# Attention over graph edges: GpSimd adds the carried row and scales the softmax shares, in a written-out program

### What does this kernel compute?

```python
q = (x @ wq + bq).reshape(n, H, D)
k = (x @ wk + bk).reshape(n, H, D)
v = (x @ wv + bv).reshape(n, H, D)
score = jnp.einsum('ehd,egd->ehg', q[A], k[B])
ssum = jax.ops.segment_sum(score, A, num_segments=n)
score = ssum / jnp.maximum(cnt, 1.0)[:, None, None]
score = jax.nn.softmax(score, axis=-1)
out = jnp.einsum('ehg,egd->ehd', score, v).reshape(n, EMB)
out = out @ wo + bo
```

### What was edited?

GpSimd gathers and scatters with index columns of the plan itself, which takes two copies per tile from ScalarE. GpSimd also multiplies `carry` by the weight and adds ScalarE's scaled sum, so that ScalarE makes no diagonal matrix and TensorE turns the finished mean with one transpose. The shares, one operation for four tiles, go from VectorE to GpSimd. GpSimd's program is written out tile by tile in place of a loop.

```diff
-        mean, diag = st.sb("mean", [P, G, D]), st.sb("diag", [P, G, D])
+        part, mean = st.sb("part", [P, G, D]), st.sb("mean", [P, G, D])
...
                 def gather(t, u):
-                    pool.wait_ge(gidx_ready, t + 1)
                     after(pool, o_ps, t - A + 1)
                     pool.sem_inc(tick, 1)
...
+                    gather_rows(pool, hs[:, u, :], H, plan.key[:, t:t + 1], bound, got[u])
 
                 def scatter(t, u):
                     pool.wait_ge(y_done, t + 1)
-                    pool.wait_ge(sidx_ready, t + 1)
                     pool.sem_inc(tick, 1)
...
-                each_phases(pool, n, [gather, (15, scatter)], A)
+                    scatter_rows(pool, Y, y[:, u, :], plan.last[:, t:t + 1], bound, put[u])
+
+                def means(t, u):
+                    after(pool, T_ps, t - G + 1)
+                    pool.tensor_scalar(mean[:, u % G, :], carry[:], weight[:, t:t + 1], None, ALU.mult).then_inc(carry_done, 1)
+                    pool.wait_ge(carry_done, t + 1)
+                    pool.wait_ge(part_done, t + 1)
+                    pool.tensor_tensor(mean[:, u % G, :], mean[:, u % G, :], part[:, u % G, :], ALU.add).then_inc(mean_done, 1)
+
+                def shares(t, u):
+                    pool.wait_ge(inv_done, t + 1)
+                    after(pool, mix_done, t + 1 - 2 * G)
+                    pool.tensor_tensor(group(prob, u), group(expd, u), heads_each(inv, u), ALU.mult).then_inc(prob_done, G)
+
+                pool.wait_ge(weighed, 1)
+                for c in range(n + 15):
+                    if c < n:
+                        gather(c, c % A)
+                    if 2 <= c < n + 2:
+                        means(c - 2, (c - 2) % A)
+                    if c >= 15:
+                        scatter(c - 15, (c - 15) % A)
+                    if 8 <= c < n + 8 and (c - 8) % G == G - 1:
+                        shares(c - 8, (c - 8) % A)
                 all_landed(pool, put, n)
...
-                each_phases(dve, n, [(6, highest), (7, totals), (8, shares), (5, products), (11, values), (6, below),
+                each_phases(dve, n, [(6, highest), (7, totals), (5, products), (11, values), (6, below),
                                      (7, inverse), (5, scores)], A)
...
                 def means(t, u):
-                    after(act, T_ps, t - G + 1)
-                    nc.scalar.mul(mean[:, u % G, :], edges[:, bass.ds((t + 1) * D, D)], plan.inv[:, bass.ds(t, 1)])
-                    nc.scalar.mul(diag[:, u % G, :], k.ident[:], weight[:, bass.ds(t, 1)]).then_inc(mean_done, 1)
+                    after(act, mean_done, t - G + 1)
+                    nc.scalar.mul(part[:, u % G, :], edges[:, bass.ds((t + 1) * D, D)], plan.inv[:, bass.ds(t, 1)]).then_inc(part_done, 1)
...
-                each_phases(act, n, [index, (3, turn), (4, take), (6, exps), (2, means), (12, turn_mixed), (14, result),
-                                     (14, targets)], A)
+                each_phases(act, n, [(3, turn), (4, take), (6, exps), (1, means), (12, turn_mixed), (14, result)], A)
...
-                    nc.tensor.matmul(psT[v][:, 0:D], mean[:, u % G, :], k.ident[:], start=True, stop=False, skip_group_check=True)
-                    nc.tensor.matmul(psT[v][:, 0:D], carry[:], diag[:, u % G, :], start=False, stop=True, skip_group_check=True)
+                    nc.tensor.transpose(psT[v][:, 0:D], mean[:, u % G, :], k.ident[:])
                     nc.tensor.transpose(psT[v][:, D:2 * D], hs[:, u, :], k.ident[:]).then_inc(T_ps, 1)
```

More of the change, by code:

```diff
@@ L943, in attend @@
         y = st.sb("y", [P, A, D])
-        gidx, sidx = st.sb("gidx", [P, A], U32), st.sb("sidx", [P, A], U32)
-        mean, diag = st.sb("mean", [P, G, D]), st.sb("diag", [P, G, D])
+        part, mean = st.sb("part", [P, G, D]), st.sb("mean", [P, G, D])
         weight = st.sb("weight", [P, s.T])
@@ L964, in attend @@
         put = [st.sem(f"put{i}") for i in range(A)]
-        gidx_ready, sidx_ready, mean_done, T_ps, T_sb, q_ps, q_sb = (
-            st.sem(x) for x in ("gidx_ready", "sidx_ready", "mean_done", "T_ps", "T_sb", "q_ps", "q_sb"))
+        carry_done, part_done, mean_done, T_ps, T_sb, q_ps, q_sb = (
+            st.sem(x) for x in ("carry_done", "part_done", "mean_done", "T_ps", "T_sb", "q_ps", "q_sb"))
         prod_done, score_done, top_done, shift_done, exp_done, total_done, inv_done, prob_done = (
@@ L1006, in gather @@
                 def gather(t, u):
-                    pool.wait_ge(gidx_ready, t + 1)
                     after(pool, o_ps, t - A + 1)
                     pool.sem_inc(tick, 1)
-                    pool.indirect_dma_start(out=hs[:, u, :], out_offset=None, in_=H,
-                                            in_offset=bass.IndirectOffsetOnAxis(ap=gidx[:, u:u + 1], axis=0),
-                                            bounds_check=bound, oob_is_err=False).then_inc(got[u], 16)
+                    gather_rows(pool, hs[:, u, :], H, plan.key[:, t:t + 1], bound, got[u])
@@ L1014, in scatter @@
                 def scatter(t, u):
                     pool.wait_ge(y_done, t + 1)
-                    pool.wait_ge(sidx_ready, t + 1)
                     pool.sem_inc(tick, 1)
-                    pool.indirect_dma_start(out=Y, out_offset=bass.IndirectOffsetOnAxis(ap=sidx[:, u:u + 1], axis=0),
-                                            in_=y[:, u, :], in_offset=None, bounds_check=bound,
-                                            oob_is_err=False).then_inc(put[u], 16)
-                each_phases(pool, n, [gather, (15, scatter)], A)
+                    scatter_rows(pool, Y, y[:, u, :], plan.last[:, t:t + 1], bound, put[u])
@@ L1064, in inverse @@
                         nc.vector.reciprocal(heads(inv, u), heads(total, u)).then_inc(inv_done, G)
[L1066 to L1071, removed]
                 def values(t, u):
@@ L1118, in turn_mixed @@
                     nc.scalar.copy(mixedT[:, u % 2, :], psM[u % 2][:]).then_inc(m_sb, 1)
-                def targets(t, u):
-                    sent(act, put, t, u)
-                    nc.scalar.copy(sidx[:, u:u + 1], plan.last[:, bass.ds(t, 1)]).then_inc(sidx_ready, 1)
                 def result(t, u):
```

### What does the profiler show before the change?

How to read it: one execution, slowest core, us unless ns; L and a number is a source line. 1 busy time by engine, 2 the same in 40 slices (tenths; PEclk the granted TensorE clock), 3 DMA queues, 4 the chain that set the end, 5 groups by cost and what they waited for, 6 DMA issues and landing times. The chain is left out here.

```text
span 5675.7 us, 89789 instructions
## 1 busy us (share of the span) xinstructions
PE 3624.1 (64%) x16661; PEld 2233.7 (39%) x16673; DVE 4018.4 (71%) x15372; ACT 3023.4 (53%) x8931; POOL 2944.0 (52%) x2843
## 2 busy tenths in 40 slices
PE   8977533999998878999933477766400005347764
PEld 5623201999995433444421355543200001114342
DVE  7789765999997982222277677778578877848763
ACT  7815300555554544554477555555356655559752
POOL 0017676566664553222200377647777755467477
PEclk9989855999999999999955699988655556569996
DMA  7802111000004763333388788876322224332122
GB/s 267 278 19 48 40 50 43 30 30 31 30 30 106 196 168 86 92 93 90 94 291 293 260 285 279 282 236 191 125 76 76 77 69 136 99 112 68 47 81 68
DMA packets 515400, 705.30 MB, mean 124 GB/s; under 512 B 129144, under 2 KB 289066, under 8 KB 515220
## 3 DMA queue, kind: packets, MB, share of 16 engines
q1 hardware_dynamic: 422676, 555.57, 31.1%
q0 software_dynamic: 92544, 147.98, 9.2%
HBM read 389.30 MB, written 329.33 MB: 127 GB/s over the span
## 5 line engine op out<-in xcount | busy, mean ns | idle before, releaser
L1394 POOL DMA_INDIRECT edge_from_rows<-normed_stream,edge_twice x200 | 209.2, 1046 | 492.0 <-DVE edge_twice L1665 385.0
L1378 DVE SCALAR_TENSOR_TENSOR mlp_u<-mlp_psU,mlp_b,mlp_t 128x512 f32<-128x512 f32 x98 | 73.5, 750 | 532.8 <-PE mlp_psU L1345 532.8
L1363 ACT ACTIVATE mlp_g<-mlp_psG,mlp_b 128x512 f32<-128x512 f32 x392 | 269.5, 687 | 332.4 <-PE mlp_psG L1339 331.9
L1394 POOL DMA_INDIRECT mlp_attr_rows<-in_edge_attr,dst_edge x200 | 199.3, 996 | 468.9 <-DMA attr_sorted<-mlp_attr_rows 429.4
L1010 POOL DMA_INDIRECT attend_hs<-normed,attend_gidx x200 | 282.1, 1411 | 220.0 <-ACT attend_gidx L1092 187.6
L1158 PE MATMUL attend_psM<-ident,attend_prod 128*128 128x128 f32 x3200 | 390.1, 275 | 0.8 <-DVE attend_prod L1080 0.8
L1158 PEld LDWEIGHTS attend_psM<-ident,attend_prod 128*128 128x128 f32 x3200 | 382.8, 192 | 3.7 <-DVE attend_prod L1080 1.4
L2486 PE MATMUL fold_psF<-dst_through,ones 128*128 128x1 f32 x2 | 0.6, 348 | 582.8 <-PEq L141 582.8
L1339 PE MATMUL mlp_psG<-mlp_t,mlp_w 128*128 128x512 f32 x784 | 354.7, 595 | 13.9 <-ACT mlp_t L1357 13.9
L1345 PE MATMUL mlp_psU<-mlp_g,mlp_w 128*128 128x512 f32 x784 | 352.3, 592 | 0.0
L1401 POOL DMA_INDIRECT out<-fold_y,dst_last x200 | 198.5, 993 | 220.8 <-ACT fold_y L2454 164.3
(11 more groups left out here) (578 smaller groups left out, 12720.6 us busy)
## 6 DMA issues: line engine op xcount, KB each, us to landing
normed_stream<-norm_xh SPq DMA_DIRECT2D x98, 512.0 KB, 2.9
edge_xh<-normed_stream SPq DMA_DIRECT2D x196, 256.0 KB
norm_xin<-in_x SPq DMA_DIRECT2D x194, 256.0 KB, 2.9
own_rows<-edge_rows SPq DMA_DIRECT2D x50, 512.0 KB
update_xh<-own_rows SPq DMA_DIRECT2D x50, 512.0 KB, 3.9
normed<-norm_h SPq DMA_DIRECT2D x98, 256.0 KB, 2.6
attended<-norm_y SPq DMA_DIRECT2D x98, 256.0 KB, 2.7
moments_y<-attended SPq DMA_DIRECT2D x98, 256.0 KB
```

Source lines behind the costliest of these rows:

```text
L1363: nc.scalar.activation(g[:, u % 2, m, :], psG[m][:], ACT.Gelu, bias=b1[:, m:m + 1]).then_inc(G_sb, 1)
L1394: pool.indirect_dma_start(out=dst, out_offset=None, in_=table, in_offset=bass.IndirectOffsetOnAxis(ap=idx, axis=0), bounds_check=bound, oo ...
```

### How long did it take before?

| what | value |
|---|---|
| median of three runs | 5688.95 us (5684.14 to 5696.76) |
| profiled execution: its own time, its span | 5677.78 us, 5675.7 us |
| busy over the span: TensorE, VectorE, ScalarE, GpSimd | 64%, 71%, 53%, 52% |
| first and last start of the attention's query-key products | 981.4 us, 1739.6 us |
| indirect DMAs of the attention on GpSimd | 200 gathers, 282.1 us busy; 200 scatters, 218.2 us busy |

### Did it help?

The edit cost 4.8% of the run time.

The changed kernel takes 5964.78 us (5958.35 to 5969.93), the kernel before beside it 5687.53 us: a ratio of 1.0484, with a 95% interval of 1.0466 to 1.0502. It is 277 us slower. The profiled execution took 5962.27 us, with a span of 5960.6 us.

What follows compares the result with a forecast made beforehand. The prediction took GpSimd to bound the attention stage: 2.96+0.57+0.14 = 3.67 us, plus 0.72 us of waiting, 4.39 us a tile against VectorE's 3.83, so 112 us more over 200 tiles: 5800 us, range 5690 to 5940 us.

Steps and rivals of the forecast that it cites:

- That GpSimd would become the bound, and not VectorE stay it: Attention stage: GpSimd needs 4.39 us a tile against VectorE's 3.83, 112 us more in 200 tiles; slower given 0.77.
- That VectorE's two-input products hold GpSimd: Attention tiles: each of 2.25 new GpSimd operations waits 0.32 us for VectorE's two-input operation, 0.72 us a tile.
- The new operations' own time: GpSimd, per tile: scaling and add 0.283 us each, by a 128x128 select, together 0.57; shares 0.14 us.
- That gather, scatter and issue would stay at 2.96 us: GpSimd's existing work per tile: gather 1.41 us, scatter 1.09 us and issue 0.45 us, 2.96 us in all.
- That VectorE would be relieved by 20 us if GpSimd's work fitted in: Rival, attention stage: GpSimd fits into gaps, VectorE keeps pace at 3.73 us a tile, saving 20 us, 5669 us; faster 0.15.

### Why was the prediction right in direction and wrong in size?

The main cause of the loss is that GpSimd became the bound of the attention stage: between 1000 and 2000 us of the changed kernel its busy and idle times add up to all 1000 us, and practically none of the idle time is a wait for another engine. It needs 5.27 us a tile, where VectorE had set 3.83 us. Most of the 1.44 us between them is time in which VectorE's two-input products hold GpSimd's operations up: with both products turned into one-input reductions of the same length, and nothing changed on GpSimd, the kernel fell from 5964.78 to 5750.70 us. A tile then took 4.19 us. Those 214 us are what holding costs the changed kernel, on the gathers and scatters as well as on the new operations; the 62 us that stay above the kernel before are GpSimd's work without it.

**That GpSimd would become the bound, and not VectorE stay it: right.** The prediction summed GpSimd's work to 4.39 us a tile, over VectorE's 3.83.

**That VectorE's two-input products hold GpSimd: right, and near in sum for the new operations, in part by luck.** The prediction read this from one long gather and took 0.32 us, by which gathers on average outlast scatters, for each of 2.25 operations, 0.72 us a tile. Measured as the difference between the changed kernel and the one with one-input products, it is 0.38 us for the scaling (996 against 619 ns), 0.29 us for the add (747 against 453) and nothing for the shares (645 in both): 0.67 us. The size hangs on where the operations fall: with the shares put back on VectorE the scaling and the add were held for 1.17 us together, and with the shares moved ahead of the scatter for 0.42 us. The Trainium skill (SBUF — State Buffer, "Who interferes with whom") says that a VectorE instruction with two SBUF inputs contends with a GpSimd instruction that reads SBUF, and that a `tensor_reduce` doesn't on trn2; the exchange of products for reductions agrees on both counts.

**The new operations' own time: the step that failed most.** The prediction priced a scaling and an add at 0.283 us each, by a select of the same shape, and the shares at 0.14 us a tile, 0.71 us in all; it said that the scaling and the add take at least that, and then used it as the price. Not held, they take 0.619, 0.453 and 0.645/4 = 0.16 us: 1.23 us. The gaps before them, 25 us in 190 tiles or 0.13 us a tile, were left out. Together that is 0.65 us a tile too little.

**That gather, scatter and issue would stay at 2.96 us: wrong.** The gather's mean rose from 1411 to 1582 ns and the scatter's from 1091 to 1161 ns, and GpSimd's idle time before them was 101 us in 190 tiles. With 299.0 and 214.9 us busy that is 3.24 us a tile, 0.28 more. With one-input products the two took 1036 and 1101 ns, so the gather's rise is more holding. The scatter's is not: its median was 1.02 us before, and 1.10 us both in the change and with one-input products. That a full GpSimd can no longer start its gathers where VectorE leaves it alone is a reading of this, not shown by a run of its own.

The two errors make 0.93 us a tile. Less the 0.05 us by which the holding of the new operations came out smaller, that is the 0.88 us between 4.39 and 5.27, or 176 us in 200 tiles, against a miss of 165 us; over the whole stage, from the first query-key product to the last, a tile took 1035.2/199 = 5.20 us.

**That VectorE would be relieved by 20 us if GpSimd's work fitted in: it never got that.** Even with the mean made as before and the shares moved ahead of the scatter, the kernel took 5697.51 us, not less than before: a product of VectorE's that began while GpSimd made the shares took 1.58 us in place of 1.21, and VectorE waited 13.3 us for the shares. Until that move, the shares waited behind a scatter that had nothing to send yet, which alone cost 72 us there; in the full change the same move gave 20 us, because GpSimd is full.

**The written-out program and the plan's indices** got no term in the prediction's sum. With these alone the kernel took 5687.74 us, the time of before, so together they needed none.

### What carries over to other kernels?

Before giving GpSimd elementwise work beside a VectorE that multiplies tensor by tensor, count three things from the trace: the operation's own time at that shape (the row of another operation of that shape is a floor at best, not a price), the holding on each new operation, and the longer holding on what GpSimd did already, its indirect DMAs among it. When one engine waits for another, look first whether the other one is full: if it is, moving the awaited step up in its order brings little (20 of 277 us here), and if it has idle time, the order can be most of the loss (72 of 81 us here, with the mean made as before).

### What did the runs show of the hardware that wasn't expected?

On GpSimd the one-input scaling by a column of weights took longer than the two-input add of the same 128x128 shape, 619 against 453 ns, both not held. The shares, twice as wide and with a repeated second input, took 645 ns.

An indirect DMA is held as well. A gather, whose list is one column of 128 indices, took 2.02 us when it began 0.13 us into a product and 1.03 us where none ran; once the products were one-input reductions, gathers took 1036 ns on average.

A scaling can be held by two products in a row. With the shares back on VectorE one that began 0.05 us into a product took 2.70 us, 2.09 more than the 0.61 us it takes alone; the second of the two products ended 2.31 us after the scaling had begun. The reverse was seen too: a product that began 0.15 us into GpSimd's shares took 1.58 in place of 1.21 us.

Taking the shares off GpSimd, or moving them in its order, shifted the holding from one operation to another more than it took it away. Against the means with one-input products, gather, scatter, scaling and add were held for 0.55, 0.06, 0.38 and 0.29 us in the change, for 0.05, 0.11, 0.81 and 0.36 us with the shares back on VectorE, and for 0.40, 0.32, 0.34 and 0.08 us with the shares ahead of the scatter: 1.28, 1.33 and 1.14 us a tile.
